# VectorE adds two field groups of a tile's first half; the reciprocal's spread runs once per half in two row tiles

## What was changed

`sums` of a half 0 takes four groups in place of five: the fourth is `e_pair`, the sum of field groups 3 and 4, which VectorE forms between the two normalises of the tile ahead. The chunks of half 0 are built in another order, so that groups 3 and 4 are there first. `psB` becomes two banks, and the spread of a half runs in one piece of 12 matmuls; each contracts 64 rows in place of 128, units `j` = 0 and 1 from different row halves into different banks. The one-hot weights `bck` and the positions of the sums in `psS` are permuted to suit. To free the bank, `psM` becomes one bank and every second round of transposes goes into `psZ`; the copy of `psZ` moves from VectorE to ScalarE, and waits keep the two uses apart. The last product takes its banks from `psA` and `psM`.

```diff
+CHUNK_AT = ((6, 7, 8, 9, 0, 1, 2, 3, 4, 5), tuple(range(CHUNKS)))
+def sum_tile(ul):
+    return 2 * (ul % 2) + ul // 2
...
+        e_pair = sb("e_pair", [P, GU * G])
-        psB = pb("psB", [P, 512])
+        psB = pb("psB", [P, 2, 512])
-        psM = pb("psM", [P, 2, 512])
+        psM = pb("psM", [P, 512])
+        turn = (psM, psZ)
...
-                for fa in range(FA):
+                groups = [E[:, e, fa] for fa in range(FA)]
+                if h == 0:
+                    groups[3:] = [e_pair]
+                for g, group in enumerate(groups):
+                    if h == 0 and g == 3:
+                        pe.wait_ge(pair_added, t + 1)
                     for ul in range(GU):
-                        mm = nc.tensor.matmul(psS[32 * ul:32 * ul + 32, 0:G], ones_f[:, h], E[:, e, fa, ul * G:(ul + 1) * G],
+                        mm = nc.tensor.matmul(psS[32 * sum_tile(ul):32 * sum_tile(ul) + 32, 0:G], ones_f[:, h], group[:, ul * G:(ul + 1) * G],
...
-            def spread(t, h, p):
+            def spread(t, h):
                 i = 2 * t + h
-                if pos(2 * i + p):
-                    pe.wait_ge(norm_done, 2 * i + p)
-                for n in range(3):
-                    if h == 0 and p == 0:
-                        pe.wait_ge(part_step, 4 * t + (1, 3, 4)[n])
-                    for j in range(2):
-                        mm = nc.tensor.matmul(psB[:, j * G:(j + 1) * G], bck[:, h, 2 * p + j, :], r_part[:, n, :],
-                                              start=n == 0 and j == 0, stop=n == 2, skip_group_check=True)
+                if pos(i):
+                    pe.wait_ge(norm_done, 2 * i)
+                if h == 0:
+                    pe.wait_ge(part_step, 4 * t + 4)
+                for p in range(2):
+                    for n in range(3):
+                        for j in range(2):
+                            rows = slice(64 * j, 64 * j + 64)
+                            mm = nc.tensor.matmul(psB[:, j, p * G:(p + 1) * G], bck[rows, h, 2 * p + j, :], r_part[rows, n, :],
+                                                  start=n == 0 and p == 0, stop=n == 2, skip_group_check=True)
...
+                if j == 1 and pos(T - 4):                      # l0_transpose: bank 1 is psZ
+                    pe.wait_ge(z_copied, T - 4)
...
                         if live(t - 1):
-                            spread(t - 1, 0, 0)
+                            spread(t - 1, 0)
...
                         chunks(9)
-                        if live(t - 1):
-                            spread(t - 1, 0, 1)
...
+                        if live(t - 2) and not past(t):        # ScalarE, ahead of chunks(3, 4)
+                            z_copy(t - 2, s)
...
+            def add_pair(t, e):
+                dve.wait_ge(exp_done, 2 * CHUNKS * t + 4)
+                if pos(t):
+                    dve.wait_ge(sum_done, 2 * t - 1)
+                v.tensor_tensor(e_pair[:], E[:, e, 3], E[:, e, 4], ALU.add).then_inc(pair_added, 1)
...
-                if live(t - 2):
+                if live(t - 2) and past(t):
                     z_copy(t - 2, s)
                 if r:
                     normalise(t - 1, 0, 0, 2 * (1 - s))
+                if live(t):
+                    add_pair(t, 2 * s)
+                if r:
                     normalise(t - 1, 0, 1, 2 * (1 - s))
```

More of the change, by code:

```diff
@@ L54, in exp_first, with past @@
     return starts(t) and t != -2
+def past(t):
+    return isinstance(t, int) and t >= TILES
 def pos(n):
     return not isinstance(n, int) or n > 0
+def sum_tile(ul):
+    return 2 * (ul % 2) + ul // 2
 def unit(h, ul):
@@ L153, in cin_kernel @@
         exp_done = sem("exp_done")
+        pair_added = sem("pair_added")
         sum_done = sem("sum_done")
@@ L352, in arg_chunk @@
             def arg_chunk(n, c, h, s):
-                fa, a = divmod(c, 2)
+                fa, a = divmod(CHUNK_AT[h][c], 2)
                 bank = ARG_BANK[c]
@@ L373, in sums @@
                     pe.wait_ge(part_step, 4 * t)
-                for fa in range(FA):
+                if h == 0 and not live(t + 2):
+                    pe.wait_ge(ks_copied, TILES)
+                groups = [E[:, e, fa] for fa in range(FA)]
[4 more added lines that the diff above has]
+                        pe.wait_ge(pair_added, t + 1)
                     for ul in range(GU):
-                        mm = nc.tensor.matmul(psS[32 * ul:32 * ul + 32, 0:G], ones_f[:, h], E[:, e, fa, ul * G:(ul + 1) * G],
-                                              start=h == 0 and fa == 0, stop=h == 1 and fa == FA - 1, skip_group_check=True)
+                        mm = nc.tensor.matmul(psS[32 * sum_tile(ul):32 * sum_tile(ul) + 32, 0:G], ones_f[:, h], group[:, ul * G:(ul + 1) * G],
+                                              start=h == 0 and g == 0, stop=h == 1 and g == FA - 1, skip_group_check=True)
                 mm.then_inc(sum_done, 1)
-            def spread(t, h, p):
+            def spread(t, h):
                 i = 2 * t + h
-                if pos(2 * i + p):
-                    pe.wait_ge(norm_done, 2 * i + p)
-                for n in range(3):
-                    if h == 0 and p == 0:
-                        pe.wait_ge(part_step, 4 * t + (1, 3, 4)[n])
-                    for j in range(2):
-                        mm = nc.tensor.matmul(psB[:, j * G:(j + 1) * G], bck[:, h, 2 * p + j, :], r_part[:, n, :],
-                                              start=n == 0 and j == 0, stop=n == 2, skip_group_check=True)
+                if pos(i):
[8 more added lines that the diff above has]
+                                                  start=n == 0 and p == 0, stop=n == 2, skip_group_check=True)
                 mm.then_inc(spread_done, 1)
@@ L398, in ksum @@
                         pe.wait_ge(z_copied, t)
+                    if live(t + 4):
+                        pe.wait_ge(misc_used, MISC * (t + 4) + 4)
                 for a in range(2):
@@ L421, in l0_transpose @@
                     n = min(CH0, C0 - c * CH0)
-                    mm = nc.tensor.transpose(psM[0:n, bank, (c - lo) * P:(c - lo + 1) * P], arg0[:, s_of[0], c * CH0:c * CH0 + n], ident[:])
+                    mm = nc.tensor.transpose(turn[bank][0:n, (c - lo) * P:(c - lo + 1) * P], arg0[:, s_of[0], c * CH0:c * CH0 + n], ident[:])
                 mm.then_inc(misc_done, 1)
@@ L429, in l0_product @@
                     n = min(CH0, C0 - c * CH0)
-                    mm = nc.tensor.matmul(psM[:, 0, 0:J], y0T[0:n, c, :], cw0_sb[0:n, c, :], start=i == 0, stop=i == NCH0 - 1)
+                    mm = nc.tensor.matmul(psM[:, 0:J], y0T[0:n, c, :], cw0_sb[0:n, c, :], start=i == 0, stop=i == NCH0 - 1)
                 if c1 == NCH0:
@@ L455, in last_product @@
                 for c in range(4 * r, 4 * r + 4):
-                    mm = nc.tensor.matmul(psA[:, n % 3, 0:J], y0T[0:CH1, (c % 8), :], big[0:CH1, c, :], start=c == 0, stop=c == NCH1 - 1)
+                    mm = nc.tensor.matmul((psA[:, 0] if n % 2 == 0 else psM)[:, 0:J], y0T[0:CH1, (c % 8), :], big[0:CH1, c, :], start=c == 0, stop=c == NCH1 - 1)
                 mm.then_inc(f_mm, 1)
@@ L470, in last_round @@
                 for c in range(4 * r, 4 * r + 4):
-                    mm = nc.tensor.transpose(psM[0:CH1, r % 2, (c % 4) * P:(c % 4 + 1) * P], zb[:, n % 2, c * CH1:(c + 1) * CH1], ident[:])
+                    mm = nc.tensor.transpose(psA[0:CH1, 1 + r % 2, (c % 4) * P:(c % 4 + 1) * P], zb[:, n % 2, c * CH1:(c + 1) * CH1], ident[:])
                 mm.then_inc(f_tr, 1)
-                if r == 0 and n > 2:
-                    pe.wait_ge(f_out, n - 2)
+                if r == 0 and n > 1:
+                    pe.wait_ge(f_out, n - 1)
                 if r:
@@ L500, in last_chunks @@
                             l0_product(T, 9, 11)
-                        if live(t - 1):
-                            spread(t - 1, 1, 1)
                         if ends(t):
@@ L552, in body @@
                         if ends(t):
-                            spread(t - 1, 1, 0)
+                            spread(t - 1, 1)
                             ksum(t - 1, 0, 1 - s, (e + 1) % 4)
@@ L583, in _, with exps @@
         def _(act):
-            def exps(n, e, cs):
+            def exps(n, e, h, cs):
                 for c in cs:
+                    fa, a = divmod(CHUNK_AT[h][c], 2)
                     act.wait_ge(arg_done, n * CHUNKS + c + 1)
@@ L588, in exps @@
                         act.wait_ge(z_done, n - 3)
-                    nc.scalar.activation(E[:, e, c // 2, (c % 2) * 2 * G:(c % 2 + 1) * 2 * G], psA[:, ARG_BANK[c], 0:2 * G],
+                    nc.scalar.activation(E[:, e, fa, a * 2 * G:(a + 1) * 2 * G], psA[:, ARG_BANK[c], 0:2 * G],
                                          ACT.Exp).then_inc(exp_done, 1)
@@ L599, in chunk_copy @@
                 n = min(CH0, C0 - lo * CH0)
```

(28 more changed lines are left out.)

## The program it belongs to

```python
for wq, wk, wv, cw in params:
    x0_wk = inputs * wk                                   # (B, 40, 32)
    x0_wv = inputs * wv
    xi_wq = res * wq                                      # (B, G, 32), G = 40, then 200
    phi = jnp.einsum('bfk,bgk->bkfg', x0_wk, xi_wq)
    alpha = jax.nn.softmax(phi, axis=2)                   # over the 40 fields f
    x = alpha * jnp.transpose(x0_wv, (0, 2, 1))[:, :, :, None]
    out = jnp.einsum('bkc,cj->bjk', x.reshape(Bb, Kk, -1), cw[0])   # 200 outputs
    outs.append(out)
    res = out
return jnp.concatenate(outs, axis=1).sum(axis=-1)
```

## Where the time went without the edit

| | before |
|---|---|
| median time of three executions | 2636.58 us |
| profiled execution: time, span | 2634.68 us, 2632.9 us |
| granted TensorE clock, mean | 0.996 |
| busy PE (matmul) | 2577.3 us, 98% |
| busy PEld (weight load) | 2183.6 us, 83% |
| busy DVE (VectorE) | 2078.5 us, 79% |
| busy POOL (GpSimd) | 2089.9 us, 79% |
| busy ACT (ScalarE) | 1763.0 us, 67% |
| chain that ended last: PE, DVE, POOL | 96%, 2%, 1% |

### Its profile

The page is one execution under the profiler, slowest core; times in us unless marked ns, Lnnn a source line. Parts: engine busy times, 40 slices in busy tenths (PEclk is TensorE's granted clock), DMA queues, the critical chain, the costliest instruction groups (busy, mean ns, idle before and its releaser), DMA issues.

```text
span 2632.9 us, 106198 instructions
## 1 busy us (share of the span) xinstructions
PE 2577.3 (98%) x35456; PEld 2183.6 (83%) x35456; DVE 2078.5 (79%) x2577; ACT 1763.0 (67%) x4097; POOL 2089.9 (79%) x1729
## 2 busy tenths in 40 slices
PE   4999999999999999999999999999999999999899
PEld 3888888888888888888888888888888888888699
DVE  6788888888888888888888888888888888888620
ACT  2767676776767676777767676777767676767522
POOL 7888888888888888888888888888888888888100
PEclk8999999999999999999999999999999999999999
DMA  3422222222222222222222222222222222223295
GB/s 131 123 57 59 59 56 60 53 64 51 60 58 58 58 58 60 52 64 52 60 56 59 58 56 59 54 63 50 62 56 58 58 58 59 54 62 92 59 234 106
DMA packets 420895, 178.20 MB, mean 68 GB/s; under 512 B 343152, under 2 KB 419952, under 8 KB 420080
## 3 DMA queue, kind: packets, MB, share of 16 engines
q1 hardware_dynamic: 420848, 177.55, 29.2%
HBM read 96.59 MB, written 80.77 MB: 67 GB/s over the span
## 4 chain that ended last, share of the span: by engine, by line
PE 96%; DVE 2%; POOL 1%; ACT 0%; issue 0%; DMA 0%; DVEq 0%; SPq 0%; POOLq 0%; ACTq 0%
PE psM L430 22%; PE psS L376 17%; PE psA L360 17%; PE psZ L403 13%; PE psB L388 11%; PE psM L422 7%; PE psA L456 3%; PE psZ L408 3%; PE psS L441 1%; PE psM L471 1%; DVE E L858 1%; POOL arg L709 0%; DVE psS L843 0%; DVE t L801 0%; DVE arg L821 0%
## 5 line engine op out<-in xcount | busy, mean ns | idle before, releaser
L589 ACT ACTIVATE E<-psA 128x400 f32<-128x400 f32 x2560 | 1168.5, 512 | 694.2 <-PE psA L360 694.0
L858 DVE TENSOR_TENSOR E<-E,psB 128x2000 f32<-128x2000 f32 x512 | 1138.3, 2223 | 253.6 <-PE psB L388 253.2
L430 PE MATMUL psM<-cw_sb,y0T 124*128 124x200 f32 (+1 forms) x3328 | 741.5, 343 | 0.0
L360 PE MATMUL psA<-q_st,a_diag 128*128 128x200 bf16 x5120 | 669.5, 250 | 7.9 <-ACT E L589 5.7
L360 PEld LDWEIGHTS psA<-q_st,a_diag 128*128 128x128 bf16 x5120 | 505.0, 118 | 91.4 <-issue 42.9
L430 PEld LDWEIGHTS psM<-cw_sb,y0T 124*128 124x128 f32 (+1 forms) x3328 | 532.5, 191 | 16.3
L376 PE MATMUL psS<-E,ones_f 128*32 128x200 f32 x10240 | 484.5, 334 | 0.8 <-ACT E L589 0.8
L737 POOL TENSOR_TENSOR arg<-arg,rec 128x1600 f32<-128x1600 f32 x124 | 357.4, 2882 | 155.6 <-DVE rec L816 155.6
L739 POOL TENSOR_TENSOR arg<-arg,s 128x1600 f32<-128x1600 f32 x124 | 452.4, 3648 | 9.7
L403 PE MATMUL psZ<-E,v_st 128*32 128x200 f32 x8192 | 393.3, 333 | 0.0
L376 PEld LDWEIGHTS psS<-E,ones_f 128*32 128x32 f32 x10240 | 307.6, 109 | 102.1 <-ACT E L589 1.0
(11 more groups left out here) (49 smaller groups left out, 2019.5 us busy)
## 6 DMA issues: line engine op xcount, KB each, us to landing
q_st<-q_parts SPq DMA_DIRECT2D x256, 200.0 KB, 3.6
a_diag<-a_parts SPq DMA_DIRECT2D x2048, 3.8 KB
q_parts<-q_out SPq DMA_DIRECT2D x128, 250.0 KB, 2.0
E<-z_dram SPq DMA_DIRECT2D x64, 250.0 KB, 9.2
q_parts<-q_out SPq DMA_DIRECT2D x128, 100.0 KB, 2.0
z_dram<-zS SPq DMA_DIRECT2D x512, 25.0 KB, 1.5
out<-ks SPq DMA_DIRECT2D x512, 0.8 KB
z_dram<-zS SPq DMA_DIRECT2D x512, 12.5 KB, 1.4
```

What stands on the lines that cost most here:

```text
L360: mm = nc.tensor.matmul(psA[:, bank, j * G:(j + 1) * G], a_diag[:, s, u, :, fa], q_st[:, s, u, :], start=True, stop=True)
L430: mm = nc.tensor.matmul(psM[:, 0, 0:J], y0T[0:n, c, :], cw0_sb[0:n, c, :], start=i == 0, stop=i == NCH0 - 1)
L589: nc.scalar.activation(E[:, e, c // 2, (c % 2) * 2 * G:(c % 2 + 1) * 2 * G], psA[:, ARG_BANK[c], 0:2 * G], ACT.Exp).then_inc(exp_done, 1)
L858: v.tensor_tensor(x, x, psB[:, 0:2 * G].unsqueeze(1).to_broadcast((P, FA, 2 * G)), ALU.mult).then_inc(norm_done, 1)
```

## Expected

TensorE was taken as the bound: 0.34 us from sums and about 1.1 from the spread shed about 1.45 us a tile; less a 0.3 to 0.4 us wait, 1.05 to 1.1 over 128 tiles, about 138 us: 2498 us, range 2462 to 2550.

## Measured

The edit cost 1.4% of the run time.

The changed kernel took 2673.25 us (median of four executions, 2671.68 to 2673.47) against 2636.91 us for the kernel before on the same chip: a ratio of 1.0137, 95% interval 1.0125 to 1.0150. It is 36 us slower; the forecast was 2498 us.

The account below looks back on a forecast made before the run.

Parts of the forecast that it names:

- TensorE bounds the kernel before: The chain of waits lies on TensorE throughout a tile, with a period of 19.18 us between first-half spreads.
- One group of the sums is worth 0.34 us: In first-half sums on TensorE, dropping one of five field groups saves 0.34 us a tile (1.70 us for 40 instructions).
- Two row tiles run side by side, the spread halves from 2.2 to 1.1 us a tile: In TensorE's spread, matmuls on two row tiles overlap, cutting about 2.2 us a tile to about 1.1.
- The pair costs VectorE about 0.9 us: Between VectorE's two first-half normalises, the 800-column add takes about 0.9 us, at a normalise's 1.11 ns a column.
- a wait of 0.3 to 0.4 us: Before the contraction with the values, TensorE waits about 0.3 to 0.4 us a tile for VectorE's second normalise.
- The copy of psZ on ScalarE would hide in slack: The 0.57 us copy, ahead of ScalarE's exponentials and copies, can delay transposes and products, mostly inside the same slack.
- The strongest way to the other side: Row tiles don't overlap; VectorE's longer chain and the moved copy give back 0.34 us and 0.1 more: near 2650 us.

## Afterwards

### Why the time rose where a fall of 138 us was predicted

**Main cause.** VectorE's added pair has both inputs in SBUF, and it starts while GpSimd is in a 2.88 us subtraction that reads SBUF too. It stands still until GpSimd's instruction ends and then needs 0.85 us more: 2.04 us on average instead of 0.98. It does so between the two normalises for which TensorE waits. With an add of the same length at the same place that read one input from PSUM (other data, so other sums), the kernel took 2537.5 us in place of 2673.25; the 135.7 us are 128 times the 1.06 us by which the add grew. With GpSimd's subtraction cut into four instructions and the add left alone, it took 2573.7 us. With the pair undone and the rest of the change kept, it took 2548.2 us. The Trainium skill states such contention in "SBUF — State Buffer", section "Who interferes with whom": a VectorE instruction with two SBUF inputs contends with a GpSimd instruction that reads SBUF, and whichever comes first has the shared read port for its whole instruction. The traces agree: 0.84 and 0.85 us from the end of GpSimd's instruction to the end of the add, whether it started 1.60 or 0.87 us ahead of that end, and GpSimd's 0.44 us product grown to 1.19 us behind it.

**TensorE bounds the kernel before: right.** With the add out of the way it bounds the changed one too, at 18.09 us a tile with no idle time ahead of the contraction.

**One group of the sums is worth 0.34 us: right.** Runs without the add, with four and with five groups in first halves, differ by 18.44 - 18.09 = 0.35 us a tile.

**Two row tiles run side by side, the spread halves from 2.2 to 1.1 us a tile: the mechanism right, the gain too large.** Twelve matmuls take 0.62 to 0.65 us, against 1.14 us with all 128 rows. The four spreads of a tile before, put at 0.51 to 0.62 us each, take 0.52, 0.51, 0.62 and 0.68 us, 2.33 together, so the spreads themselves fell by 1.08 us. But the chunk matmuls right behind a spread became slower: two that took 0.17 us take 0.30 us, and six that took 0.52 us take 0.65 us. These 0.13 us, twice a tile, are most of what separates the 0.74 us that this part of the change brought (19.18 to 18.44 us a tile with the pair undone) from the 1.1 us forecast. Six chunk matmuls took 0.65 us in the kernel before as well where they followed matmuls on column tiles. The Trainium skill, "TensorEngine Tiling (Array Packing)", section "Key Properties", says that changing the tiling mode drains TensorE; these rows fit it, though no run tried that cause by itself.

**The pair costs VectorE about 0.9 us: the step that failed.** It was priced at 1.11 ns a column from a normalise. That instruction reads one input from PSUM, and it took 2.18 to 2.24 us in all 512 cases of the changed kernel, whatever GpSimd did; the add reads both from SBUF. The term of 0.9 us measured 2.04 us, and the price by column was not the fault: alone, the add took 0.98 us. The forecast had the second normalise end 6.1 us after the spread began, and a wait of 0.3 to 0.4 us. The trace has the contraction start 7.55 us after the spread in one tile and 6.83 us in the next, and 1.1 us of idle TensorE a tile (97.0 us over 87 tiles). The chain itself, normalise, add, normalise, then TensorE, was seen rightly; the size of the add alone turned 18.3 us a tile, with one input in PSUM, into 19.4. In that run the chain cost TensorE 0.23 us a tile, near the 0.3 to 0.4 us forecast, and its 2537.5 us are still 39 us above the forecast of 2498: that rest is mostly the smaller gain from the spread.

**The copy of psZ on ScalarE would hide in slack: right.** The runs without the add, with the pair undone and with the add reading PSUM all keep it, and the waits of TensorE in their loops show none for ScalarE. After the loop it is not free: from the last spread to the end the kernel before takes 116.5 us, the changed one 121.1 us, 4.6 of the 36 us. Which of the changes to the banks and copies there costs them was not tried.

**The strongest way to the other side** was put at row tiles that don't overlap and a chain that gives the rest back, near 2650 us. The time did end on that side, but the row tiles overlapped; it was the longer VectorE chain, all but the 4.6 us behind the loop. A slower kernel had been given a chance of 0.03, and the stretching of the add by GpSimd was not among the ways to it. When the overlap was taken away, the kernel took 2702.7 us.

### What to carry to other kernels

Price a VectorE instruction from rows with the same places of the operands, not only the same columns: with GpSimd at work beside it, the add took 0.98 us with one input in PSUM and 2.04 us with both in SBUF. Before adding a two-SBUF-input instruction on VectorE's path, look at what GpSimd runs at that moment; what is left of the instruction under way is about the price (1.60 us left, 1.46 us more for the add; 0.87 us left, 0.74 us more). Here, reading one input from PSUM took all of it away (the add 0.98 us), and cutting GpSimd's instruction in four took most of it (1.25 us). When a change frees the bounding engine of 1 us a tile, redraw the chain of the next engine with every term measured: here TensorE shed 1.09 us (19.18 to 18.09 us a tile), VectorE's chain took in an add of 2.04 us for a wait of 1.05 us that had stood between its normalises, and the tile came to 19.4 us.

### What the runs showed that was not expected

A delay ahead of the contended instruction made the run cheaper than it should have been: the spread 1.01 us a tile longer cost only 0.23 us, because the add then met GpSimd's subtraction later, or just over, and took 1.40 us in place of 2.08. A GpSimd subtraction of 400 columns takes 0.86 us where a quarter of the 1600-column one would be 0.72 us. And a run of bf16 matmuls behind the 64-row ones takes about 0.13 us longer than behind 128-row ones.
